# Splitting the wait for the input loads, and reordering VectorE's work in the causal attention of a two-layer transformer kernel

**Trace summary.** One profiled execution on the slowest core, in us unless ns is written; L12 is line 12 of the kernel. 1 busy time (PEld: TensorE's weight loads), 2 busy tenths in 40 slices (PEclk: granted clock), 3 DMA queues, 4 the chain that ended last, 5 costly groups with the idle time before them and its releaser, 6 DMA issues.

```text
span 8976.2 us, 106575 instructions; the slowest of 8 cores (8922.2 to 8976.2 us)
## 1 busy us (share of the span) xinstructions
PE 7660.6 (85%) x38382; PEld 3632.3 (40%) x38952; DVE 2091.5 (23%) x3606; ACT 1718.9 (19%) x3986; POOL 1403.8 (16%) x1621
## 2 busy tenths in 40 slices
PE   5775999999999999999999999999967777767675
PEld 2452444444444444444444444444424444442232
DVE  2223111111111111111111111111132222224342
ACT  3332101101101011011011010110124444442121
POOL 0000222222222222222222222222210000000000
PEclk8787999999999999999999999999985555558887
DMA  2111777877778778777777787787731111102343
GB/s 49 12 10 13 65 68 71 76 71 72 74 70 76 70 68 76 68 71 73 71 73 73 72 76 66 69 75 69 72 39 28 29 30 31 27 24 48 95 113 89
DMA packets 1835785, 543.97 MB, mean 61 GB/s; under 512 B 1669393, under 2 KB 1816849, under 8 KB 1835281
## 3 DMA queue, kind: packets, MB, share of 16 engines
q0 software_dynamic: 1664144, 419.57, 50.3%
q1 hardware_dynamic: 171138, 117.56, 4.7%
HBM read 948.02 MB, written 8.39 MB: 107 GB/s over the span
## 4 chain that ended last, share of the span: by engine, by line
PE 70%; DMA 13%; DVE 6%; issue 6%; ACT 4%; DVEq 0%; ACTq 0%; SPq 0%; POOLq 0%; POOL 0%
PE pbig L913 18%; PE pbig L922 18%; PE pb L1007 14%; DMA wbuf<-w_down 7%; PE pb L1277 3%; DMA wbuf<-w_up 3%; PE pbig L540 2%; ACT arenaA L1352 2%; PE pb L649 2%; PE pt L1267 1%; PE pbig L1242 1%; PE pbig L243 1%; DMA wbuf<-w2t 1%; DVE arenaA L1369 1%; DVE xln L337 1%
## 5 line engine op out<-in xcount | busy, mean ns | idle before, releaser
L1007 PE MATMUL pb<-arenaA,wbuf 128*128 128x512 bf16 x8029 | 1835.4, 384 | 166.6 <-DMA wbuf<-w_down 153.6
L913 PE MATMUL pbig<-xln,wbuf 128*128 128x512 bf16 x8027 | 1924.6, 380 | 46.7 <-DMA wbuf<-w_up 34.4
L922 PE MATMUL pbig<-xln,wbuf 128*128 128x512 bf16 x8027 | 1922.2, 379 | 8.7
L948 DVE TENSOR_TENSOR arenaA<-tmp,pbig 128x512 bf16<-128x512 f32 x1024 | 703.9, 687 | 2890.1 <-PE pbig L922 2856.1
L1007 PEld LDWEIGHTS pb<-arenaA,wbuf 128*128 128x128 bf16 x8192 | 787.5, 98 | 1224.3 <-issue 354.1
L913 PEld LDWEIGHTS pbig<-xln,wbuf 128*128 128x128 bf16 x8192 | 793.1, 98 | 1032.3 <-issue 107.0
L922 PEld LDWEIGHTS pbig<-xln,wbuf 128*128 128x128 bf16 x8192 | 802.4, 98 | 969.7 <-issue 5.6
L938 ACT ACTIVATE tmp<-pbig 128x512 f32<-128x512 f32 x1024 | 611.3, 597 | 2917.5 <-PE pbig L913 2917.3
L883 POOL DMA_DIRECT2D wbuf<-w_gate x512 | 448.1, 875 | 2426.7 <-PE pbig L913 2413.7
L990 POOL DMA_DIRECT2D wbuf<-w_down x512 | 447.7, 877 | 1623.4 <-PE pb L1007 1621.9
L1022 DVE TENSOR_TENSOR tmp<-pb,cwB 128x512 f32<-128x512 f32 x256 | 177.0, 691 | 1688.5 <-PE pb L1007 1688.5
(11 more groups left out here) (179 smaller groups left out, 4145.8 us busy)
## 6 DMA issues: line engine op xcount, KB each, us to landing
wbuf<-w_gate POOLq DMA_DIRECT2D x512, 256.0 KB, 4.8
wbuf<-w_up POOLq DMA_DIRECT2D x512, 256.0 KB, 5.7
wbuf<-w_down POOLq DMA_DIRECT2D x512, 256.0 KB, 5.5
wbuf<-w1t SPq DMA_DIRECT2D x64, 512.0 KB, 4.1
wbuf<-w2t SPq DMA_DIRECT2D x32, 1024.0 KB, 5.5
arenaA<-x SPq DMA_DIRECT2D x4, 2048.0 KB, 20.5
tmp<-w1t SPq DMA_DIRECT2D x32, 256.0 KB, 2.6
wbuf<-w1t SPq DMA_DIRECT2D x32, 256.0 KB, 2.6
```

The source lines that it names most:

```text
L913: ins = t.matmul(gb.t[:, :], gsl[:, 128 * k:128 * (k + 1)], c.xln[:, T * k + hs0 + 512 * c2:T * k + hs0 + 512 * (c2 + 1)], start=(k == 0), ...
L922: ins = t.matmul(ub.t[:, :], usl[:, 128 * k:128 * (k + 1)], c.xln[:, T * k + hs0 + 512 * c2:T * k + hs0 + 512 * (c2 + 1)], start=(k == 0), ...
L948: c.sV.inc(v.tensor_tensor(out=h[:, 1024 * m + 512 * c2:1024 * m + 512 * (c2 + 1)], in0=tsrc[:, :], in1=ub.t[:, :], op=ALU.mult))
L1007: ins = t.matmul(db.t[:, :], wb[:, 4096 + 128 * kk:4096 + 128 * (kk + 1)], h[:, 1024 * kk + 512 * c2:1024 * kk + 512 * (c2 + 1)], start=(k ...
```

**Starting point.**

| what | value |
|---|---|
| time, median of 4 runs | 9022.32 us (8985.66 to 9958.98) |
| the single times | 9958.98, 8985.66, 9034.79, 9009.84 us |
| profiled execution: its time, its span | 8977.77 us, 8976.2 us |
| TensorE busy | 7660.6 us, 85% of the span |
| VectorE busy | 2091.5 us, 23% |
| ScalarE busy | 1718.9 us, 19% |
| attention, 7100 to 7200 us: TensorE, VectorE, ScalarE busy | 68.71, 31.40, 38.73 us of 100 |
| attention, 7100 to 7200 us: granted TensorE clock | 0.50 |
| start, 35 to 40 us: granted TensorE clock | 1.00 |

**Computes.**

```python
x = x + _L0_attn_ref(_layernorm(x), ...)
x = x + _L0_ffn_ref(_layernorm(x), ...)
x = x + _L1_attn_ref(_layernorm(x), L1_attn_w_qkv, L1_attn_w_out)
x = x + _L1_ffn_ref(_layernorm(x), ...)

def _L1_attn_ref(x, w_qkv, w_out):          # NH = 16 heads of HD = 64, t = 2048
    qkv = jnp.einsum('btd,ed->bte', x, w_qkv).reshape(b, t, 3, NH, HD)
    q, k, v = jnp.moveaxis(qkv, 2, 0)
    scores = jnp.einsum('bqhd,bkhd->bhqk', q, k) * SCALE
    causal_bias = (1.0 - jnp.tril(jnp.ones((t, t), dtype=x.dtype))) * -10000.0
    attn = jax.nn.softmax(scores + causal_bias, axis=-1)
    out = jnp.einsum('bhqk,bkhd->bqhd', attn, v)
    return jnp.einsum('btd,ed->bte', out.reshape(b, t, D_OUT), w_out)
```

**Modification.** The four loads of x get a semaphore each, and each group of four transposes waits only for the load that brings its tiles. In the attention, VectorE copies the transposed units of query tile qt+1 before it normalizes query tile qt, where it did so after; the planned counts of its semaphore follow the new order. No instruction is added or removed on any engine's data path.

```diff
 def _transpose_pipe(c, pairs, src_of, dst_of, ident, banks, pre_wait=None,
-                    evac="scalar"):
+                    evac="scalar", quad_wait=None):
...
         for g, q in enumerate(quads):
             bank = banks[g % nb]
+            if quad_wait is not None:
+                quad_wait(t, g)
             wt(t, pe_wait[g])
...
+    ld_sems = [c.dx[0], c.dx[3], c.dx[4], c.dx[5]]
+    ld_tk = []
+
     @c.block.sync
     def _(s):
         for i in range(4):
-            c.dx[0].inc(s.dma_start(out=stage[:, 4096 * i:4096 * (i + 1)],
-                                    in_=xr[:, 4 * i:4 * (i + 1), :]), 16)
-    ld_t = c.dx[0].t
+            ld_sems[i].inc(s.dma_start(out=stage[:, 4096 * i:4096 * (i + 1)],
+                                       in_=xr[:, 4 * i:4 * (i + 1), :]), 16)
+            ld_tk.append(ld_sems[i].t)
 
     pairs = [(ti, k) for ti in range(NT) for k in range(ND)]
 
     def pre(t):
-        wt(t, ld_t, const_t)
+        wt(t, const_t)
+
+    def quad_wait(t, g):
+        ti = pairs[4 * g][0]
+        wt(t, ld_tk[ti // 4])
...
@@ emit_l1attn, the plan of the semaphore counts
+            if qi > 0:
+                plan_ktwork(qt_order[qi - 1])
             npass = len(passes(qt))
             for hloc in range(2):
                 v_n += (1 if npass == 2 else 0) + 2
                 nrm_t[(hloc, qt)] = (c.sV, v_n)
                 rs_war[hloc] = (c.sV, v_n)
-            if qi > 0:
-                plan_ktwork(qt_order[qi - 1])
...
@@ emit_l1attn, VectorE
             for qi, qt in enumerate(reversed(range(NT))):
                 kext = 128 * (qt + 1)
                 npass = len(passes(qt))
+                if qi > 0:
+                    emit_ktev(qt + 1)
                 for hloc in range(2):
                     wt(v, exp_t[(hloc, qt, npass - 1)])
...
-                if qi > 0:
-                    emit_ktev(qt + 1)
             emit_ktev(0)
```

More of the change, by code:

```diff
@@ L199, in emit_load_x_transposed @@
         dst_of=lambda it: c.xT[:, T * it[1] + 128 * it[0]:T * it[1] + 128 * (it[0] + 1)],
-        ident=c.id_f32[:], banks=c.pb[0:4], pre_wait=pre)
+        ident=c.id_f32[:], banks=c.pb[0:4], pre_wait=pre, quad_wait=quad_wait)
 def emit_ln(c, ready_t):
```

**Forecast.** The prediction took the attention to be bound by a chain across engines, not TensorE's rate. Savings of 90, 78 and 17 us, about 185 us off some 9010, gave 8825 us, range 8740 to 8910.

**Outcome.** The kernel now needs 2.5% less time.

The change makes the kernel faster: the ratio of the times is 0.9753, with a 95% interval of 0.9716 to 0.9789. The undisturbed executions took 8758.0 to 8789.5 us, where those of before took 8976.6 to 9034.8 us.

The account below looks back on a forecast made before the run.

Parts of the forecast that it names:

- The wait for the copy: Attention: TensorE stands still while VectorE's copy of transposed units queues behind the current tile's normalization; 211 us in all.
- The long steps: Attention, before the third unit: copying first takes about 1.4 us off each of 64 steps, 90 us.
- The short steps: Attention, before the product with v: 0.35 of 1.24 us remain, so 88 x 0.9 is 78 us less.
- The clock: TensorE's granted clock, read as 0.50, expected to stay; a rise would carry the time below 8740 us, chance 0.07.
- The way to lose: Attention: later normalizing holds back the next exponential; 1 us more on each of 120 steps gives about 9115 us.
- The loads: Kernel start: three quarters of the 128 transposes of x can run before the last load lands, saving 17 us.

**Why the prediction was right.**

The forecast was 185 us less, 8825 us in a range of 8740 to 8910; the kernel took 8758 to 8790 us undisturbed, 2.5% less than before, and on another chip 8795 us, 2.1% less. The main cause is VectorE's order in the attention: with the new order alone the attention took 1200.9 us on the mean against 1382.8, and the kernel 8786 us against 8970.

- **The wait for the copy.** The prediction said that TensorE stands still because the copy of the transposed units (up to 8 tiles each, in two PSUM buffers) queues behind a normalization which needs the last exponential. That was right. In one step of the trace before, the first unit was transposed near 7100.1 us, and its copy began at 7101.58, right behind the second normalization; after the change, the copy starts as soon as the unit is there. The waits for copies fell from 211 to 57 us. The page "TensorE: Matmul & The Clock Gate" of the Trainium skill (section "Architectural detail: the array is 16× 32×32, not 1× 128×128") states that VectorE's queue is strictly first in, first out; the trace agrees, with a copy that stood ready 1.5 us behind work it did not need.
- **The long steps**, whose transposes come in four units, were to give 1.4 us each, 90 us, before the third unit. The wait gave less: 101.6 us became 35.0, about 1.0 us in each of 64 steps. The prediction had let the second unit's transposes hide the copy in full. But the copy of a whole unit took 0.69 us, with handovers around it, and the second unit has between one and eight transposes; with four of them, 0.59 us of wait remained. What the wait did not give, TensorE's shorter busy time did: with the new order in the long steps alone the attention took 111 us less, and on core 7, which gained 114, its idle time gave 50 us of that and its busy time 64.
- **The short steps**, with two units, were to give 78 us before the product with v. With the new order in them alone, that wait fell from 109 to 29 us, and the attention by 71 us. This term was right.
- **The clock** was the term left out of the sum: the prediction expected it to stay at the lower level and gave 0.07 to a rise that would carry the time below 8740 us. It had read 0.50 in one stretch of 100 us, where the mean over the attention was 0.58. The clock rose in part, from a mean of 0.58 to 0.66 over the attention, nearly all of it from the long steps: 0.65 (core 7) with the new order in those alone, 0.58 (core 4) with it in the short ones alone. TensorE's busy time for the same matmuls fell by 62 us of the 182 that core 0 gained, and its idle time by the other 120. The forecast for the attention was 168 us, all of it idle time, of which some 120 came; that the attention still gave 185 us is in part luck, since a term outside the sum made up for what the waits fell short of. That the clock is not the main cause is shown by a run with ten matmuls of no use put into TensorE's waits of each step and the old order kept: the clock rose to 0.70, and the attention shrank by 63 us only. The new order in the short steps alone took 71 us off the attention at a clock that stayed at 0.58. How much of the 62 us of busy time the stage would have gained without the new order is not separated. The same page of the Trainium skill (section "What's actually happening") says that the gate goes by how busy TensorE has been recently; the run with matmuls of no use agrees, since it only made TensorE busier.
- **The way to lose**, the later normalization holding back the next exponential, did not come about. In a long step after the change the second normalization ends at 6914.91 us, and the exponential starts at 6915.78, when ScalarE is done with its own earlier work. The slack was smaller than the 8 us that the prediction read behind the normalization's old place: the copies of the later units now stand ahead of it, the last of them ends at 6912.85, and 2.9 us are left for it. That was enough. What came back is small: TensorE's wait for the exponentials before the scores grew from 129 to 143 us, and some 20 us of new waits stand before the product with v.
- **The loads**, split so that the transposes of x start with the first of the four, were to give 17 us. They give them at the start, where the layernorm's first matmul moved from 57.4 to 39.8 us, and 16 to 17 us are still there when the experts begin, at 902 us in place of 919. Behind the experts, a stage of 5750 us whose cores differ by some 50 us, the traces don't show them: the attention begins 7 us earlier. The split loads alone gave a ratio of 0.9987 (0.9969 to 1.0004), which holds both nothing and the full 17 us, while the mean span of the undisturbed dies fell by some 16 us. The prediction carried this term to the end as if nothing lay between; some of it seems to arrive, and how much remains open.

**What to carry to other kernels.**

Where an engine that works in program order serves two chains, let it first serve the one whose input is ready and for which another engine stands still, and look up how long the other result can wait: here one swapped block was worth 2%. Read the size of such a gain from what will still stand between the two ends (the copy itself and its handovers), not from the wait as a whole. A gain at the start of a program is not a gain at its end until it has been followed through the stages between.

**What the runs showed that was not expected.**

The granted clock answers to work that is of no use: 152 us of matmuls whose result is not used, put into TensorE's waits with the old order kept, raised it from 0.59 to 0.70 over the attention and cut TensorE's busy time on the kernel's own work from 977 to 845 us on core 4 (997.1 less 151.8). Yet the stage shrank by only 63 us, since the rest of the faster work turned into waits. The scores waited 146 us for the exponentials, where it had been 132, and the waits for the copies and the added matmuls together took 267 us, where the waits alone had been 206. VectorE and ScalarE were busy for 366 and 590 us there, as before (366 and 592).
